# A decoder layer on one core: the opening loads split over four semaphores and put in the order of their use, with new instruction orders on all engines

## The edit

The single list of loads becomes five groups. SP issues, in this order: the context, taps and w_xp (`FRONT_SP`, on `front_in`), x, rel (`rel_in`), the seven of `ATTENTION` (`attention_in`: wc, wq, wk, wv and three bias columns) and the four of `LATE` (`late_in`: d_row, bd_row, wd, bv_col). ACT issues w_in (`proj_in`) and the four of `FRONT_ACT` (on `front_in`: w_dt, a_exp, cb_col, db_col). So SP has 16 loads where it had 12, and ACT 5 where it had 9.

```diff
-        load(wc[:], Wc.rearrange("(c p) n -> p c n", p=P))
-        load(wq[:], Wq.rearrange("(c p) n -> p c n", p=P))
...
-        ALL_LOADED = 16 * len(LOADS)
-        CONSTS = 10
...
+        FRONT_ACT = [(w_dt[:], dt_proj_w.rearrange("(c p) n -> p c n", p=P)),
+                     (a_exp[:], A_log.rearrange("(c p) n -> p c n", p=P)),
+                     (cb_col[:], conv_b.rearrange("(c p) -> p c", p=P)),
+                     (db_col[:], dt_proj_b.rearrange("(c p) -> p c", p=P))]
+        FRONT_SP = [(taps[:], conv_w.rearrange("(c p) n -> p c n", p=P)), (w_xp[:], x_proj_w)]
...
+        FRONT_IN = 16 * (len(FRONT_ACT) + len(FRONT_SP))
+        ATTENTION_IN = 16 * len(ATTENTION)
+        LATE_IN = 16 * len(LATE)
+        CONSTS = 6
...
 @block.tensor
-            pe.wait_ge(weights_in, ALL_LOADED)
             pe.wait_ge(consts_done, CONSTS)
+            pe.wait_ge(proj_in, 16)
             for d in range(2):
                 for c in range(EC):
-                    last = tr(bank_a[d][:, c * P:(c + 1) * P], w_in[:, c, d * P:(d + 1) * P], ident[:])
+                    last = tr(bank_f[d][:, c * P:(c + 1) * P], w_in[:, c, d * P:(d + 1) * P], ident[:])
                 last.then_inc(setup_T, 1)
...
+            def front_columns():
+                pe.wait_ge(front_in, FRONT_IN)
+                for c in range(EC):
+                    tr(bank_m[0][:, c * DBL:(c + 1) * DBL], w_xp[:, c * P:(c + 1) * P], ident[0:DBL, 0:DBL])
+                for c in range(EC):
+                    last = tr(bank_m[1][0:DR, c * P:(c + 1) * P], w_dt[:, c, :], ident[:])
+                last.then_inc(setup_T, 1)
+                pe.wait_ge(setup_ev, 2)
+
+            def relative_bias():
+                pe.wait_ge(rel_in, 16)
+                mm(bank_f[2][:, 0:P], flip[:], rel[:], start=True, stop=True).then_inc(setup_T, 1)
...
 @block.scalar
+            def decay_rates():
+                act.wait_ge(front_in, FRONT_IN)
+                nc.scalar.activation(a_neg[:], a_exp[:], ACT.Exp).then_inc(a_ready, 1)
+                act.wait_ge(a_ready, 1)
+                nc.scalar.activation(a_neg[:], a_neg[:], ACT.Identity, scale=-1.0).then_inc(a_ready, 1)
```

Besides, the calls of every list stand in another order on all five engines. Each list does the same calls as before; SP's spreads and weight blocks are interleaved anew too. In `tile()` on DVE the calls between the end of a product and its low differ:

```diff
                 product(row(b, w), 0)
                 scan(b, 4 * w, 1)
-                gather(b, 4 * w - 1, 2)
-                residual3(row(b, w - 1), w - 1)
                 low(row(b, w), 0)
+                quantise(row(b, w + 1), b - 1, w + 1)
```

More of the change, by code:

```diff
@@ L198, in decoder_layer @@
         f_free = [sem(f"f_free{i}") for i in range(3)]
[L200 removed]
+        proj_in = sem("proj_in")
+        front_in = sem("front_in")
+        attention_in = sem("attention_in")
+        late_in = sem("late_in")
+        rel_in = sem("rel_in")
         consts_done = sem("consts_done")
+        columns_done = sem("columns_done")
         const_step = sem("const_step")
```

1545 lines of the change are left out of this document (784 added, 761 removed).

## The computation

```python
x = layernorm(x + attention(x))          # reduce to 256, q k v, 16 heads, windows of 128, relative bias
x = layernorm(x + state_space(ctx, x))   # below
x = layernorm(x + ffn(x))                # rms norm, quantise to 8 bits, ternary weights sign(W), silu gate

# state_space(ctx, z):
x = in_proj_w @ ctx                      # 512 channels
u = silu(conv4(x) + conv_b)              # causal, 4 taps
dt_lo, Bm, Cm = split(x_proj_w @ u)      # 16 + 16 + 16 rows
delta = softplus(dt_proj_w @ dt_lo + dt_proj_b);  A = -exp(A_log)
state = state * exp(delta * A) + (delta * u) * Bm   # a scan over 512 steps, 16 states
y = (sum over states of state * Cm + D * u) * silu(z)
```

## The kernel as it stood

| | us |
|---|---|
| three timed runs | 989.22, 989.76, 994.29 |
| median | 989.76 |
| the profiled execution | 994.08 |
| its span, from first to last instruction | 992.4 |
| busy: DVE / PE / ACT / POOL | 865.3 / 844.2 / 659.4 / 440.6 |
| mean granted clock of TensorE, share of full | 0.901 |

### Its profile

The page is one execution under the profiler, slowest core; times in us unless marked ns, Lnnn a source line. Parts: engine busy times, 40 slices in busy tenths (PEclk is TensorE's granted clock), DMA queues, the critical chain, the costliest instruction groups (busy, mean ns, idle before and its releaser), DMA issues.

```text
span 992.4 us, 12690 instructions
## 1 busy us (share of the span) xinstructions
PE 844.2 (85%) x4258; PEld 532.1 (54%) x4258; DVE 865.3 (87%) x1200; ACT 659.4 (66%) x1115; POOL 440.6 (44%) x259
## 2 busy tenths in 40 slices
PE   1987887799978988999979889989978889876997
PEld 1446575585446565665446555665446565553453
DVE  0388999999799899999789999999789999999564
ACT  1586556566679586886687687886777687783332
POOL 2025755552335473542355564551365654554000
PEclk9997667769888889999998998999989999999899
DMA  7022323330100020100101121100000010000000
GB/s 221 31 77 76 106 96 129 95 97 11 44 11 33 22 75 22 37 18 12 44 12 33 33 75 29 36 11 12 23 13 31 33 41 25 32 13 11 11 12 32
DMA packets 29215, 43.92 MB, mean 44 GB/s; under 512 B 6128, under 2 KB 10096, under 8 KB 29152
## 3 DMA queue, kind: packets, MB, share of 16 engines
q1 hardware_dynamic: 25808, 41.74, 13.0%
q10 hardware_dynamic: 3344, 1.38, 0.6%
HBM read 38.78 MB, written 4.33 MB: 43 GB/s over the span
## 4 chain that ended last, share of the span: by engine, by line
DVE 45%; PE 29%; issue 15%; ACT 8%; POOL 2%; SPq 1%; DMA 1%; DVEq 0%; POOLq 0%; ACTq 0%
DVE h L1463 16%; DVE acc L1480 11%; PE bank_f L2355 3%; PE bank_a L2214 3%; PE bank_m L2331 3%; DVE s_pT L1348 2%; PE bank_f L2430 2%; DVE p_lo L1548 2%; ACT L896 2%; DVE g_p L1544 2%; DVE neg_max L1354 2%; PE bank_a L2259 2%; ACT d_a L861 2%; ACT L861 2%; PE bank_m L2297 2%
## 5 line engine op out<-in xcount | busy, mean ns | idle before, releaser
L514 POOL TENSOR_TENSOR b_x<-u,b_row 128x1024 f32<-128x1024 f32 x124 | 315.4, 2549 | 274.7 <-DVE h L1463 273.9
L1463 DVE TENSOR_TENSOR_SCAN h<-d_a,b_x 128x1024 f32<-128x1024 f32 x128 | 294.5, 2309 | 1.5 <-ACT d_a L861 1.5
L2331 PE MATMUL bank_m<-ident,h 128*128 128x128 f32 x1024 | 179.5, 309 | 51.6 <-DVE acc L1480 40.7
L861 ACT ACTIVATE d_a<-delta,a_neg 128x511 f32<-128x511 f32 x256 | 168.9, 712 | 33.1 <-DVE h L1463 32.7
L2331 PEld LDWEIGHTS bank_m<-ident,h 128*128 128x128 f32 x1024 | 134.6, 160 | 99.1 <-DVE h L1463 37.5
L1480 DVE SCALAR_TENSOR_TENSOR acc<-bank_m,c_cols,acc 128x512 f32<-128x512 f32 x256 | 185.8, 737 | 1.9 <-PE bank_m L2331 0.2
L896 ACT ACT_TABLE_LOAD x48 | 61.6, 1283 | 56.6 <-PE bank_f L2355 56.4
L791 ACT ACTIVATE s_pT<-s_pT,neg_max 128x128 f32<-128x128 f32 x256 | 81.4, 389 | 18.1 <-DVE neg_max L1354 18.0
L502 POOL TENSOR_TENSOR rs<-ve,neg_half 128x1 f32<-128x1 f32 (+1 forms) x36 | 36.3, 1009 | 120.1 <-DVE neg_mean L1565 69.0
L2241 PE MATMUL bank_a<-k_par,qT 32*128 32x256 f32 x256 | 79.6, 433 | 8.0 <-DVE s_pT L1348 6.1
L2259 PEld LDWEIGHTS bank_a<-v_aug,s_pT 128*128 128x128 f32 x512 | 70.8, 212 | 11.1 <-ACT s_pT L799 7.0
(11 more groups left out here) (180 smaller groups left out, 1476.7 us busy)
## 6 DMA issues: line engine op xcount, KB each, us to landing
b_row<-bc_rows SPq DMA_DIRECT2D x64, 256.0 KB, 3.1
x_next<-in_x_dram SPq DMA_DIRECT2D x4, 1024.0 KB, 5.5
y<-in_L_ffn_W_g_dram SPq DMA_DIRECT2D x16, 256.0 KB, 2.7
xn<-in_L_ffn_W_u_dram SPq DMA_DIRECT2D x16, 256.0 KB, 2.7
g_p<-in_L_ffn_W_d_dram SPq DMA_DIRECT2D x16, 256.0 KB, 3.0
out_dram<-y SPq DMA_DIRECT2D x16, 256.0 KB, 2.0
cx<-in_ctx_dram SPq DMA_DIRECT2D x4, 512.0 KB, 5.1
wc<-in_L_attn_Wc_dram SPq DMA_DIRECT2D x1, 512.0 KB, 10.0
```

Source lines behind the costliest of these rows:

```text
L514: nc.gpsimd.tensor_tensor(b_x[:, half], du[:, halves(half)], b_row[:, n % 2].unsqueeze(1).to_broadcast([P, EH, S]), ALU.mult)\
L861: last = nc.scalar.activation(d_a[:, half, c, 1:S], delta[:, half * EH + c, 1:S], ACT.Exp, scale=a_neg[:, half * EH + c, bass.ds(n, 1)])
L1463: nc.vector.tensor_tensor_scan(flat(h[:, (n + 1) % 2, halves(half)]), flat(d_a[:, half]), flat(b_x[:, half]), 0.0, ALU.mult, ALU.add).then ...
L2331: last = tr(bank_m[bank][:, c * P:(c + 1) * P], h[:, (n + 1) % 2, c, i * P:(i + 1) * P], ident[:])
```

## On the chip

The edit saved 1.2% of the run time.

The changed kernel takes 979.67 us (median of 4 runs, 977.07 to 985.62), the kernel before, timed beside it, 989.89 us. The ratio is 0.9881, 95% interval 0.9833 to 0.993: 10 us faster by the medians, 12 by the ratio. The forecast was 965 us, 25 less than before, with a range of its own from 960 to 973; the measured time lies outside it. The profiled execution took 981.77 us, its span is 980.0 against 992.4.

The account below looks back on a forecast made before the run. VectorE was taken as the bound inside sequences, with savings only in its idle time: loads and setup -12, opening -6, seams -7, tiles and tail 0, so -25 us from 989.8 to 965 us, own range 960 to 973.

Parts of the forecast that it names:

- Bound before: Inside a sequence VectorE is the bound; idle time lies before its first instruction, before the first scan, in seams and tail.
- start: Loads and setup: split waits let the input projection start at 15.5 us against 27.62, worth -12 us.
- Turns packet by packet: Loads at the start: both DMA rings alternate packets whatever their size, so front_in is full at about 14.0 us.
- the slow passes counted again: Start: the first input projection passes run at half clock as before, since TensorE idles from 10.2 to 14.0 us.
- the hidden weight block: Start, ScalarE: the first sign()'s weight block lands at 19.8 us, before ScalarE needs it at about 20.6; no cost.
- Opening, -6: Up to the first scan: reordering cuts VectorE's waits for magnitude and scores; sum -7.1, taken as -6 us.
- The 9.4 us: Opening: VectorE's wait for the first magnitude falls to about 5 us with dt_projection ahead of hidden, saving 4.4.
- the 2.6 changes its name: Opening: the 2.6 us wait for skip_T becomes relu(0,2) waiting for a magnitude behind table load, exponential and sign.
- Seams, -7: Between sequences: dt_projection(1) no longer behind both hidden; -3 us for each of two seams, -1 for first_seam.
- Tiles, 0: Tiles and tail: VectorE's idle share in tiles is 1.7 of 130 us and the work is the same, so 0.
- rival (d): Tiles: VectorE waits at low(), up to 1.3 us at 48 places, 62 us, 1027 us if full; chance 0.05.
- (a): Whole kernel: only the loads pay, opening and seams give -2 instead of -13, 975.8 us; chance 0.22.

Follow-up runs that it names:

- k8: Changed kernel with all small front_in loads on SyncE's queue ahead of x_next, w_in alone on ScalarE's, first weight block loaded ahead of late loads: 972.06 us.
- k2: Changed kernel with TensorE waiting for all loads before its first transpose, loads keeping their new order and queues: the gain over the kernel before fell to 0.45%.
- k6: Kernel before with only the new loads, waits and setup, all engine lists and SyncE's old: ratio 0.9892 to the kernel before.
- k5: The changed kernel itself, unedited, timed a second time: ratio 0.9867 to the kernel before.
- k19: Changed kernel with the opening's three add_out_bias on GpSimd moved behind du_1(0): nothing to be seen in the time; relu(0,0) at 37.9 us against 38.8.
- k3: Changed kernel with the four lists of first_seam as before: slower than the changed kernel, first_seam 112.3 us, the next tile 54.2 instead of 45.4.
- k7: Changed kernel with VectorE's quantise moved to where GpSimd is still (in tile() behind two gathers): ratio 0.9869 against the changed kernel's 0.9867.
- k12: Changed kernel with the old lists of tile, seam and ending, and SyncE's old loop over later sequences: ratio 0.9911 against the changed kernel's 0.9867.
- k4: Changed kernel with the four lists of ending as before: ratio 0.9828 against the changed kernel's 0.9867.
- k13: Changed kernel with 48 extra TensorE transposes in first_seam: ratio 0.9885 against the changed kernel's 0.9867.
- k14: Changed kernel with 48 extra TensorE transposes in context_T of the six tiles: ratio 0.9894 against the changed kernel's 0.9867.
- k15: Changed kernel with dt_projection(0,2) and (0,3) ahead of hidden(0,0), magnitudes ahead of the first exponential and decay_rates: first_input at 60.2 us instead of 57.8.
- k16: Small front loads first on SyncE's queue, Silu table loaded early, silu_u before relative_bias and first sign on ScalarE: 968.84 us, 0.973 of the kernel before.

## Looking back

### Why the prediction was right and wrong

**Bound before, start: right.** Turns packet by packet, front_in near 14, TensorE standing before the small transposes, the slow passes counted again (8.84 us; 7.10 and 7.14 where it did not stand, k8 and k2), the hidden weight block: all came. The term was -12; measured -11.6 at the first convolution, -10.8 as a kernel (k6), though k6's trace kept 4.6 to its end. The 77 KB put down to ScalarE's ring count taps, which SyncE loads; it is 70 KB, and nothing hangs on it. Left out was only the part of GpSimd: with add_out_bias put ahead of du_1 and released by late_in at 19.9 us, it fell on the convolutions and cost 2.0 us there, 2.7 in k5 (k19). I had looked for what is queued behind that wait, not at what it would run beside.

**Opening, -6: wrong in size.** The 9.4 us did become 5.6 to 7.2 and the scan went ahead of the scores. But "the 2.6 changes its name" was 3.5 to 5.2 us, since the second pair of dt_projection stands behind hidden as the first had, the 2.7 for the scores stayed at 1.3 to 2.5, and a wait of 1.4 for hidden came in. Together these waits were 12.6 us in after and 16.7 in k3 and k7, against 14.7 before. From the first convolution to tile_first the change saved 2.5 us in after, 0.2 in k5 and 2.3 in k12; in k3, k4, k7, k13 and k14 it lost 1.1 to 3.7. The step that failed here is taking two named waits for removed time: most of it came back along the chain of projections, magnitude, exponential, hidden and logarithm, and in k15 what was moved ahead in it made something else later. The sum also had one value for a stretch that differs by 6 us between executions, along with TensorE's granted clock.

**Seams, -7: the step that failed most.** From tile_first to the end after gained nothing: +1.8 us where -7 was forecast (in k5 -0.7). The two long seams themselves came as forecast: seam(1) gave 4.7 and seam(2) 2.1 to 6.2, against 3 each, with the higher clock told above in part of it. First_seam, forecast -1, took 2.1 us more together with its next tile, 0.5 less in k4, k12 and k14. What the sum had at nothing took the rest: the tiles behind seam(1) and seam(2) were 1.5 and 1.8 us longer, and the ending 3.4 (0.3 in k5). The new lists put quantise beside GpSimd's b_x. In tile(2,1) quantise took 3.8 us of VectorE for 2.5 before, and when k7 moved it away, tile(2,1) and tile(3,1) fell from 47.0 and 46.6 us to 45.4 and 45.6. The prediction had asked only which waits the order removes, and not which instructions it sets side by side. By time the lists of tile, seam and ending are worth 4.4 (k12), a difference whose interval includes zero.

**Tiles, 0, and rival (d).** That the low() waits would not come was right: none is over 0.5 us, and tile(1,2) lasts 44.9 us after and 44.6 before. VectorE as the bound of the tiles was right too (k14). But "the work is the same, so 0" left out that the same instruction can take longer in another place, as told under the seams.

**The sum.** In after's trace the three terms are -11.6, -2.5 and +1.8, against -12, -6 and -7. By time they are -10.8, about 0 to -2.5 and about -4.4: -15 to -18 against a measured -10 to -13, with an interval of 5 on each. Of the four cases, (a), only the loads pay, 975.8, was nearest, and it had 0.22. The forecast treated three sizes read from one execution as certain, where two of them were waits in a chain. That k16 ends 26 us under its kernel before, as much as was forecast, is no support for it: some 6 us of that come from another order of the small loads.

### What to carry to other kernels

Put the small loads that gate the first work alone at the head of a queue: beside large packets on another queue they take as long as those do. Of a reordering, count only the time from the chain's start to its end, since a wait that is taken out of the middle can come back behind it, as here in k15, and look at which engines' instructions fall on each other afterwards. Before a section's length is put down to its list, compare it in several executions with the granted clock beside it. The list that issues the loads has to be changed together with the lists of the engines.

### What was not expected of the hardware

VectorE's xn, started while GpSimd's b_x runs, took more than four times as long (2.28 us for 0.49) and ended 0.28 us after it; a convolution beside GpSimd's adds took 1.83 us for 0.75. A table load of 1.28 us on ScalarE could be moved into idle time by one activation of a single column. And kernels that do the same work in another order were granted mean clocks from 0.887 to 0.903, which go with differences in time larger than those of most edits; the cause is open. With the same lists, the opening took 85.1 to 91.3 us as the granted clock of 20 to 60 us was 1.00 to 0.91.
